# A recommendation tower: the third 12500-row table moves from one-hot picking to the gather queue, and the engines' orders are rewritten

## The chip, the cores and the metric

The kernel runs on one core of a Trainium2 chip. The metric is the device time of one execution in microseconds; lower is better. "Own time" below is the time of the one execution that the profiler recorded.

## The reference, cut to what matters

512 samples have 50 categorical fields. Field f of a sample picks one row of 16 floats out of table f. Ten of the picked tables have 1000 rows, thirteen have 1250, and the larger ones 12500 or 125000. The 50 rows of a sample are multiplied with each other (a 50x50 Gram matrix of which the 1225 products above the diagonal are kept), 16 dense values are appended, and three layers follow.

```
e = stack([tbl_f[ids[:, f]] for f in range(50)], axis=1)     # 512 x 50 x 16
z = einsum('bid,bjd->bij', e, e)[:, I, J]                    # 1225 pairs, I < J
h = concatenate([z, dense_ctx], axis=1)                      # 512 x 1241
h = maximum(h @ W_top1 + b_top1, 0)                          # 512 x 512
h = maximum(h @ W_top2 + b_top2, 0)                          # 512 x 256
y = h @ W_top3                                               # 512 x 1
```

## The kernel before, in words

**Two ways to fetch a row.** 24 fields (those with the largest tables) are gathered: GpSimd issues indirect DMAs from one loop (L340 to L345), each of which fetches 128 rows. The batch is worked in 16 steps of 32 samples; a step needs six gathers, so there are 96, in order of the steps, all in one queue and with nothing between them. The other 26 fields are picked on chip. The table lies in SBUF; VectorE or ScalarE makes a one-hot matrix (128x512) from the ids (`one_hot`), TensorE multiplies the table by it, and VectorE masks the result to the right one of 8 rows (`mask`). Each float32 table is split beforehand in two parts (`hi` on ScalarE, the rest `lo` on VectorE), so each one-hot is used by two matmuls. A table of 1000 or 1250 rows (23 fields, `SMALL`) needs one such pair of matmuls (L422, L423), some with a few extra rows (L435, `extra_rows`). A table of 12500 rows (3 fields, `MIDS`) needs 12 pairs (L450, L452, `mid_part`), 12 one-hots (9 on VectorE, 3 on ScalarE), a 768 KB load and its own split into two parts. Masked results of up to six fields are folded together by 16 matmuls (`add_up`, L478); ScalarE then puts them into `xt` (`place_sums`).

**Turning.** What the gathers bring lies sample-major and must be turned: `turn_step(k)` (L492, 24 small matmuls into the one buffer `tr`) waits for all six gathers of step k and for `tr` to be free; ScalarE copies it to `xt` (`place_left`, L697).

**The steps.** For step k VectorE (`spread`, L908, five instructions) and ScalarE (`lay_out`, L750, three) lay `xt` out as a block-diagonal `bd`; TensorE multiplies (`multiply`, L592, L597, L603); VectorE and ScalarE take the products out (`take`). For steps 8 to 15 the turn of step k is the first thing that TensorE does in step k, so that VectorE's and ScalarE's laying out of step k can start only after it. Steps 0 to 7 are turned ahead of their step.

**The first layer** is worked in seven chunks of steps (`CHUNKS`: steps 0-1, 2-3, 4-7, 8-11, 12-13, 14, 15). `top1(c, start, stop)` does the blocks start to stop of the 13 blocks of chunk c. Chunks 2 and 3 are done with split operands, three matmuls for a block (L526 to L528); the others with plain float32 (L515, L519). Then ScalarE copies the result (`copy_h1`, L758), TensorE transposes it (`turn(c)`, L537), VectorE applies the ReLU (`relu_h1`), and `top2` (L551) is the second layer. `last`, `turn_y` and `lay_y` make the outputs.

**What sets the order.** Every engine's order is written out by hand. TensorE's dictionaries `middle[k]` (between the turn and the multiply of step k) and `after[k]` (behind the multiply) place the pieces of `top1`, `turn` and `top2` among the steps; ScalarE and VectorE have such dictionaries too. SP issues nearly all plain loads in one queue, among them a roundtrip of the split ids through DRAM (`scratch`, L360 to L365) on which the one-hots from the third field on depend. After the picking, `keep_busy(8)` (L610) runs matmuls whose result is not used.

Of the kernel before, what the change touches and what calls it, by code (L numbers as in the profile page):

```python
# [32 lines left out]
PICKED = FIELDS - GATHERED  # L33
# [3 lines left out]
MIDS, MID = 3, 12500  # L37
# [4 lines left out]
TABS = SMALL + EXTRAS // 4  # L42
assert EXTRAS == 16 and LONGS % 4 == 1
# [28 lines left out]
GATHERS = STEPS * PER_STEP_GATHERS  # L72
# [41 lines left out]
def field_order(sizes):  # L114

    order = sorted(range(len(sizes)), key=lambda f: (-sizes[f], f))
    return sorted(order[GATHERED:], key=lambda f: (sizes[f], f)) + order[:GATHERED]
# [52 lines left out]
def build(nc, table, idx, picked_ids, mid_ids, tabs_in, mids_in, const_in, rest_in, w1_in, w2_in, b2_in,  # L170
# [4 lines left out]
    with ExitStack() as ctx:  # L175
# [8 lines left out]

        ids = sb("ids", [P, 2, GATHERS], i32)
        rows = sb("rows", [P, GATHERS], i32)
# [6 lines left out]
        NM = (MIDS + 1) * BATCH // P  # L193
# [95 lines left out]
        turned, xt_ready = sem("turned"), sem("xt_ready")  # L289
        bd_low, bd_high, h1_added = sem("bd_low"), sem("bd_high"), sem("h1_added")  # L290
# [57 lines left out]
        def _(sp):  # L348
# [32 lines left out]
            sp.dma_start(mid_low.rearrange("(p x) -> p x", x=NM), qm8[QUAD:P, :]).then_inc(qm_written, 16)  # L381
# [16 lines left out]
            sp.wait_ge(mid_lo_ready, 3)  # L398
            load_mid(2)
# [10 lines left out]
        def _(pe):  # L410
# [73 lines left out]
            def turn_step(k):  # L484

                if k:
                    pe.wait_ge(xt_ready, k)
                pe.wait_ge(gathered[k], 16 * PER_STEP_GATHERS)
# [5 lines left out]
                mm.then_inc(turned, 1)  # L494

            def top1(c, start=0, stop=K1):
# [12 lines left out]
                for k in range(start, stop):  # L509
# [103 lines left out]
            for pair in range(PICKED // 2 - 1):  # L613
# [36 lines left out]
        def _(act):  # L650
            act.dma_start(pid[:, :], picked_ids).then_inc(pid_here, 16)
            act.dma_start(mid[:, :], mid_ids).then_inc(mid_here, 16)
            act.dma_start(const[:, :], const_in).then_inc(const_here, 16)
            for i in range(2):
                act.dma_start(tabs[:, TAB_PARTS[i], :], tabs_in[:, TAB_PARTS[i], :]).then_inc(tabs_here[i], 16)

# [36 lines left out]
            def place_left(k):  # L693
# [3 lines left out]
                nc.scalar.copy(xt[:, k, :, PICKED:FIELDS], src).then_inc(xt_ready, 1)  # L697
# [24 lines left out]
            for n in range(SMALL):  # L722
                if n == 19:
                    place_left(0)
# [8 lines left out]
            for n in range(SMALL, HOTS):  # L733
                m, c = divmod(n - SMALL, CHUNKS_OF)
                if n in (26, 30, 42, 54):
                    place_left([26, 30, 42, 54].index(n) + 1)
# [34 lines left out]
            def relu_h2t():  # L771
# [25 lines left out]
        def _(dve):  # L797
# [8 lines left out]
            dve.wait_ge(mid_here, 16)  # L806
            nc.vector.tensor_scalar(qm32[:, 0, :], mid[:, :], 3, None, ALU.logical_shift_right).then_inc(mid_split, 1)
            nc.vector.tensor_scalar(qm32[:, 1, :], mid[:, :], LOW - 1, None, ALU.bitwise_and).then_inc(mid_split, 1)
            dve.wait_ge(mid_split, 2)
            nc.vector.tensor_copy(qm16[:, :], qm32[:, 0, :]).then_inc(qm_ready, 1)  # L810
            nc.vector.tensor_copy(qm8[:, :], qm32[:, 1, :]).then_inc(qm_ready, 1)
# [60 lines left out]
            for g in range(SMALL):  # L872
# [12 lines left out]
                if g == 1:  # L885
                    mask(0)
                if g >= SMALL - 3:
                    rest_of_mid(0, g - SMALL + 3)
            for n in range(SMALL, HOTS):
# [3 lines left out]
                if m < 2 and c == 3:  # L893
                    mask(SMALL - 3 + 2 * m)
                if m == 2 and c == 3:
                    mask(SMALL + 1, 1)
                if c % 4 == 3 and m + 1 < MIDS:
                    rest_of_mid(m + 1, c // 4)
            mask(SMALL + 2, 1)
            dve.wait_ge(small_ready, len(BATCHES))  # L900

# [58 lines left out]
            def take(k):  # L960
# [6 lines left out]
                for half in range(2):  # L967
# [5 lines left out]
            middle = {8: [(relu_h1, 0)], 9: [(relu_h1, 1)], 14: [(relu_h1, 3), (lay_y, 1)], 15: [(relu_h1, 4), (last, 2)]}  # L973
            after = {2: [(split_w1, 0)], 3: [(split_w1, 1)], 4: [(split_w1, 2)], 5: [(split_w1, 3)], 6: [(split_w1, 4)],
                     7: [(split_w1, 5, 6, 7)], 8: [(split_w1, 8, 9, 10)], 9: [(split_w1, 11, 12)], 10: [(last, 0)],
                     11: [(relu_h1, 2), (lay_y, 0)], 12: [(last, 1)],
# [84 lines left out]
```

## Time and profile before

| | us |
|---|---|
| median of 3 runs | 158.88 |
| the three runs | 157.16, 158.88, 161.77 |
| own time of the profiled execution | 157.12 |
| its span, first to last instruction | 155.3 |

Views of the profile used below: the page's first part (busy time of each engine), stretches (busy time of each engine between two moments), and timelines (start, duration, engine, line, operation, operands and count, and in brackets the idle time before it with what ended it). All moments are us from the start of the span. L12 is line 12 of the kernel before. Durations of matmuls in a timeline are longer than the distance from one to the next, since they overlap.

### The profile page before, as it was taken

The page shows a single profiled execution, that of the slowest core. Times are in us where ns is not written, and L with a number is a line of the kernel's source. Part 1 is how long each engine was busy: PE and PEld are TensorE (multiplying, and loading weights), DVE is VectorE, ACT ScalarE, POOL GpSimd, SP SyncE. Part 2 cuts the span into 40 slices and gives each one's busy share as a digit, 9 for nine tenths or more (in the row PEclk, how much of TensorE's full clock was granted, in tenths as well). Part 3 has the DMA queues.
Part 4 walks back from the last instruction along what each step waited for, and adds up shares of the span by engine and source line. Part 5 has one row for each costly group of instructions (what it writes and reads, how often), then busy time and mean ns, then how long its engine had stood idle before and what let it go on. Part 6 is the DMA issues. An engine that isn't in the chain of part 4 may idle for free.

```text
span 155.3 us, 4867 instructions
## 1 busy us (share of the span) xinstructions
PE 133.8 (86%) x2048; PEld 86.0 (55%) x2048; DVE 94.4 (61%) x229; ACT 78.7 (51%) x175; POOL 96.2 (62%) x100
## 2 busy tenths in 40 slices
PE   0093797969979999798999979599989998999994
PEld 0091444445566756495554537477767774555554
DVE  2366699669999990196998674763343330507152
ACT  2173898399566853196796653651423041324110
POOL 1777777777787877777777777777777770000000
PEclk9999699999999999999999999869999999999999
DMA  4939999699791000000000000000000000000000
GB/s 131 306 85 349 289 389 362 222 336 420 229 319 21 6 6 10 7 11 11 11 11 11 6 11 6 13 9 11 6 11 8 12 11 2 0 4 0 4 0 1
DMA packets 8951, 14.18 MB, mean 91 GB/s; under 512 B 3041, under 2 KB 5857, under 8 KB 8674
## 3 DMA queue, kind: packets, MB, share of 16 engines
q1 hardware_dynamic: 5138, 12.39, 23.0%
q0 software_dynamic: 3072, 0.79, 4.8%
q10 hardware_dynamic: 720, 0.70, 1.3%
q8 instruction: 16, 0.26, 0.7%
q14 instruction: 5, 0.04, 0.1%
HBM read 13.84 MB, written 0.03 MB: 89 GB/s over the span
## 4 chain that ended last, share of the span: by engine, by line
PE 76%; DMA 8%; DVE 8%; issue 4%; ACT 3%; ACTq 0%; DVEq 0%
PE h1p L519 9%; PE gram L592 7%; PE h2p L551 6%; PE gram L450 6%; PE h1p L526 5%; PE gram L452 5%; PE h1p L528 4%; PE h1p L527 4%; DMA scratch<-qh 4%; PE gram L422 4%; PE h2p L519 4%; PE tr L492 3%; DMA z<-scratch 3%; PE gram L597 3%; PE h1tp L537 3%
## 5 line engine op out<-in xcount | busy, mean ns | idle before, releaser
L343 POOL DMA_INDIRECT emb<-in_table,rows x96 | 95.9, 999 | 31.9 <-issue 28.9
L908 DVE TENSOR_SCALAR bd<-xt,const 128x200 f32<-128x200 f32 x80 | 22.2, 344 | 18.4 <-ACT xt L697 17.3
L833 DVE SCALAR_TENSOR_TENSOR masked<-z,const,gram 128x1024 f32<-128x1024 uint8 (+1 forms) x13 | 15.5, 1194 | 10.5 <-PE gram L435 9.3
L750 ACT ACTIVATE bd<-xt,const 128x200 f32<-128x200 f32 x48 | 18.6, 453 | 1.1 <-PE gram L603 0.2
L592 PE MATMUL gram<-bd,xt 128*32 128x80 f32 x512 | 16.4, 237 | 1.8 <-DVE bd L908 1.8
L592 PEld LDWEIGHTS gram<-bd,xt 128*32 128x32 f32 x512 | 12.1, 112 | 10.6 <-DVE bd L908 5.4
L519 PE MATMUL h1p<-w,z 128*64 128x512 f32 (+1 forms) x72 | 15.5, 604 | 1.2 <-ACT z L765 0.8
L690 ACT ACTIVATE onehot<-apart 128x512 fp32r<-128x512 f32 x20 | 12.6, 632 | 6.3 <-PE gram L452 4.9
L422 PE MATMUL gram<-onehot,hi 128*128 128x512 f32 x23 | 11.6, 505 | 4.2 <-DVE onehot L852 2.5
L697 ACT COPY xt<-tr 128x96 f32<-128x96 f32 x16 | 3.9, 242 | 22.4 <-PE tr L492 22.4
L597 PE MATMUL gram<-bd,xt 128*32 128x24 f32 (+1 forms) x512 | 14.6, 187 | 0.0
L597 PEld LDWEIGHTS gram<-bd,xt 128*32 128x32 f32 x512 | 13.9, 109 | 0.1
L610 PE MATMUL h2p<-const 128*128 128x128 f32 x32 | 5.8, 356 | 7.4 <-DMA const<-in_const 7.4
L526 PE MATMUL h1p<-w_hi,z_lo 128*128 128x512 f32 x26 | 11.2, 431 | 1.1 <-ACT h L758 1.1
L852 DVE TENSOR_SCALAR onehot<-qm,const 128x512 fp32r<-128x512 uint16 x27 | 11.3, 477 | 0.0
L450 PE MATMUL gram<-onehot,hi 128*128 128x512 f32 x24 | 10.0, 416 | 0.9 <-DVE onehot L852 0.9
L528 PE MATMUL h1p<-w_hi,z_hi 128*128 128x512 f32 x26 | 10.2, 394 | 0.0
L527 PE MATMUL h1p<-w_lo,z_hi 128*128 128x512 f32 x26 | 10.2, 392 | 0.0
L422 PEld LDWEIGHTS gram<-onehot,hi 128*128 128x128 f32 x23 | 4.9, 211 | 9.4 <-issue 4.1
L423 PE MATMUL gram<-onehot,lo 128*128 128x512 f32 x23 | 9.9, 431 | 0.0
L551 PE MATMUL h2p<-w,h1t 128*128 128x256 f32 (+1 forms) x32 | 9.5, 444 | 0.1
L840 DVE TENSOR_TENSOR w_lo<-w,w_hi 128x512 fp32r<-128x512 f32 x13 | 8.6, 694 | 1.7 <-ACT w_hi L717 1.3
(103 smaller groups left out, 233.8 us busy)
## 6 DMA issues: line engine op xcount, KB each, us to landing
bd<-in_mids SPq DMA_DIRECT2D x3, 768.0 KB, 6.5
emb<-in_table,rows POOLq DMA_INDIRECT x96, 2.4
z<-scratch SPq DMA_DIRECT2D x2, 768.0 KB, 6.3
w<-in_w SPq DMA_DIRECT2D x1, 1536.0 KB, 11.3
w<-in_w SPq DMA_DIRECT2D x1, 1280.0 KB, 8.6
w<-in_tabs SPq DMA_DIRECT2D x4, 256.0 KB, 5.9
w<-in_w SPq DMA_DIRECT2D x2, 512.0 KB, 3.6
z<-scratch SPq DMA_DIRECT2D x1, 640.0 KB, 7.6
```

The lines of the kernel that those rows point to most:

```text
L343: pool.indirect_dma_start(out=emb[:, k, u, h * DIM:(h + 1) * DIM], out_offset=None, in_=table[:, :], in_offset=bass.IndirectOffsetOnAxis(a ...
L422: nc.tensor.matmul(pick[:, g % 4, :], hi[:, g, :], onehot[:, g % NOH, :], start=True, stop=False)
L450: nc.tensor.matmul(pick[:, g % 4, :], mid_hi[m][:, c, :], onehot[:, n % NOH, :], start=c == 0, stop=False)
L519: mm = nc.tensor.matmul(h1_of[c][n * w:n * (w + 1), :], z_of(c)[:, k, :], w1[:, k, :], start=k < ways, stop=k + ways >= K1 - spare)
L526: nc.tensor.matmul(h1p[:, :], of_lo, w1_hi[:, k, :], start=k == 0, stop=False)
L527: nc.tensor.matmul(h1p[:, :], of_hi, w1_lo[:, k, :], start=False, stop=False)
L528: mm = nc.tensor.matmul(h1p[:, :], of_hi, w1_hi[:, k, :], start=False, stop=k == K1 - 1)
L551: mm = nc.tensor.matmul(h2p[0:n, 0:H2], h1t[:, i % 2, m, 0:n], w2[:, m, :], start=m == 0, stop=m == MS - 1)
L592: nc.tensor.matmul(pairs_at(k, b, QUAD * t)[:, :, 0:SET], xt[:, k, b, SET * t:SET * t + QUAD], moving[:, :, SET * t:SET * (t + 1)], start= ...
L597: nc.tensor.matmul(pairs_at(k, b, QUAD * q)[:, :, SET:SET + n], xt[:, k, b, SET * t:SET * t + QUAD], moving[:, :, SET * t + c:SET * t + c ...
L750: cp = nc.scalar.mul(bd[:, k % NBD, o, :, :], xt[:, k, :, 0:FIELDS], const[:, C_MASK + o:C_MASK + o + 1])
L908: cp = nc.vector.tensor_scalar(bd[:, k % NBD, o, :, :], xt[:, k, :, 0:FIELDS], const[:, C_MASK + o:C_MASK + o + 1], None, ALU.mult)
```

## The change

- The third table of 12500 rows is no longer picked. Its field becomes the last one in the order of fields and is gathered, by four indirect DMAs for all 512 samples. They stand in GpSimd's loop behind the gathers of step 2 and ahead of those of step 3. So there are 100 gathers.
- `turn_alone` turns that field once for all steps (8 small matmuls), within the first 12500-row field's picking; ScalarE's `place_alone` copies it. `turn_step(3)`, and both engines' first laying out, wait for that.
- Of the picking, 24 matmuls, 12 one-hots, an `extra_rows`, three splits and a 768 KB load go.
- The turns move: steps 0 and 1 to pairs 7 and 9, step 2 into the first 12500-row field, step 4 into the second, step 5 behind step 0, step 6 behind step 3, step 7 behind step 5.
- In the steps, pieces of `top1`, `turn`, `top2`, `last`, `relu_h1` and `split_w1` are placed anew. Every step from 8 to 15 now has a piece of `top1` between its turn and its multiply. `top1(2, ...)` waits for `h1_copied` 1 and no longer 2 (chunk 1's result lies in another buffer), and for each block of `w1_lo` by itself.
- SP issues the roundtrip of the split ids ahead of two table loads; the ids of the 12500-row fields are loaded and split later.

```
@@ constants
-PICKED = FIELDS - GATHERED
+ALONE = 1
+PICKED = FIELDS - GATHERED - ALONE
-MIDS, MID = 3, 12500
+MIDS, MID = 2, 12500
-GATHERS = STEPS * PER_STEP_GATHERS
+UNITS_ALONE = LOCALS // QUAD
+GATHERS = STEPS * PER_STEP_GATHERS + UNITS_ALONE * HALVES
+ALONE_AFTER = 2
@@ GpSimd
             for k in range(STEPS):
+                if k == ALONE_AFTER + 1:
+                    for u in range(UNITS_ALONE):
+                        for h in range(HALVES):
+                            n = STEPS * PER_STEP_GATHERS + u * HALVES + h
+                            pool.indirect_dma_start(
+                                out=alone[:, u, h * DIM:(h + 1) * DIM], out_offset=None, in_=table[:, :],
+                                in_offset=bass.IndirectOffsetOnAxis(ap=rows[:, n:n + 1], axis=0)).then_inc(alone_gathered, 16)
@@ SP
-            load_tabs(2)
-            load_tabs(3)
             sp.wait_ge(qh_ready, 1)
...
             sp.dma_start(small_bytes.rearrange("a (p x) -> p a x", p=P), qh8[:, :, :]).then_inc(scratch_ready, 16)
+            load_tabs(2)
+            load_tabs(3)
...
-            sp.wait_ge(mid_lo_ready, 3)
-            load_mid(2)
@@ TensorE
-                        mid_part(g - SMALL)
+                        mid_part(g - SMALL, between={6: [(turn_step, 2)], 10: [(turn_alone,)]})
...
+                if k == ALONE_AFTER + 1:
+                    pe.wait_ge(alone_ready, 1)
...
+            def turn_alone():
+
+                pe.wait_ge(xt_ready, ALONE_AFTER + 1)
+                pe.wait_ge(alone_gathered, 16 * UNITS_ALONE * HALVES)
+                for u in range(UNITS_ALONE):
+                    for q in range(SIDES):
+                        own = slice(QUAD * q, QUAD * (q + 1))
+                        mm = nc.tensor.matmul(tr[own, QUAD * u:QUAD * (u + 1)], alone[own, u, :],
+                                              const[own, C_ID + QUAD * q:C_ID + QUAD * (q + 1)], start=True, stop=True)
+                mm.then_inc(alone_turned, 1)
...
-                        pe.wait_ge(h1_copied, c)
+                        pe.wait_ge(h1_copied, 1 if c == 2 else c)
...
-                    for part in PIECES:
-                        if k == part.start and c == SPLIT[0]:
-                            pe.wait_ge(w1_lo_ready, part.stop)
+                    if c == SPLIT[0]:
+                        pe.wait_ge(w1_lo_ready, k + 1)
...
-            for pair in range(PICKED // 2 - 1):
+            for pair in range(PICKED // 2):
...
-                if pair in (5, 7, 9):
-                    turn_step((pair - 5) // 2)
+                if pair in (7, 9):
+                    turn_step((pair - 7) // 2)
             turn_step(3)
-            pe.wait_ge(masked_ready, PICKED // 2 - 2)
-            mid_part(1)
+            pe.wait_ge(masked_ready, PICKED // 2 - 1)
+            mid_part(1, between={4: [(add_up, 3)], 9: [(turn_step, 4)]})
             extra_rows(SMALL + 1)
-            turn_step(4)
-            mid_part(2, between={4: [(add_up, 3)], 8: [(turn_step, 5)]})
-            extra_rows(SMALL + 2)
...
             middle = {2: [(top1, 0, 0, 2)], 3: [(top1, 0, 2, 4)], 4: [(top1, 0, 4, 6)], 5: [(top1, 0, 6, 8)],
-                      6: [(top1, 0, 8)], 8: [(turn, 0), (top1, 1, 8)], 10: [(top2, 0)], 11: [(top1, 2, 9, 12)],
-                      12: [(top1, 3, 3, 6)], 13: [(top1, 3, 8, 11)], 14: [(top1, 4, 4, 8)],
-                      15: [(turn, 4), (top1, 5, 0, 8)]}
-            after = {0: [(turn_step, 6)], 4: [(turn_step, 7)], 6: [(top1, 1, 0, 4)], 7: [(top1, 1, 4, 8)],
-                     8: [(top1, 2, 0, 4), (turn, 1)], 10: [(top1, 2, 4, 9), (turn_y, 0)],
-                     11: [(top1, 2, 12), (turn, 2), (top1, 3, 0, 3)], 12: [(top2, 1), (top1, 3, 6, 8)],
-                     13: [(top1, 3, 11), (turn_y, 1), (top1, 4, 0, 4), (turn, 3)], 14: [(top1, 4, 8), (top2, 2)],
+                      6: [(top1, 0, 8)], 8: [(top1, 1, 8)], 9: [(top1, 2, 3, 6)], 10: [(top1, 2, 8, 10)], 11: [(top1, 2, 10)],
+                      12: [(top1, 3, 4, 7)], 13: [(top1, 3, 10)], 14: [(top1, 4, 6, 10)], 15: [(top1, 5, 0, 8)]}
+            after = {0: [(turn_step, 5)], 3: [(turn_step, 6)], 5: [(turn_step, 7)], 6: [(top1, 1, 0, 4)],
+                     7: [(top1, 1, 4, 8), (turn, 0)], 8: [(top1, 2, 0, 3), (turn, 1)], 9: [(top2, 0), (top1, 2, 6, 8)],
+                     10: [(turn_y, 0)], 11: [(turn, 2), (top1, 3, 0, 4)], 12: [(top2, 1), (top1, 3, 7, 10)],
+                     13: [(turn_y, 1), (turn, 3), (top1, 4, 0, 6)], 14: [(top1, 4, 10), (top2, 2), (turn, 4)],
...
@@ ScalarE (order of the steps)
-            after = {1: [(place_left, 6)], ...
+            after = {0: [(place_left, 5)], 1: [(split_w1, 0)], 2: [(split_w1, 1)], 3: [(place_left, 6), (split_w1, 2)],
+                     4: [(split_w1, 3)], 5: [(place_left, 7), (split_w1, 4)], 6: [(copy_h1, 0), (split_w1, 5, 6)],
+                     7: [(split_w1, 7)], 8: [(copy_h1, 1), (split_w1, 8)], 9: [(split_w1, 9, 10)], 10: [(split_w1, 11, 12)],
+                     11: [(copy_h1, 2)], 13: [(copy_h1, 3)], 14: [(copy_h1, 4)],
...
@@ VectorE (order of the steps)
-            middle = {8: [(relu_h1, 0)], 9: [(relu_h1, 1)], 14: [(relu_h1, 3), (lay_y, 1)], 15: [(relu_h1, 4), (last, 2)]}
+            middle = {8: [(relu_h1, 0)], 9: [(relu_h1, 1)], 10: [(last, 0)], 13: [(last, 1)], 15: [(last, 2), (relu_h1, 4)]}
...
```

## Rows read from the trace of the kernel before

**Rows 1.** The page's first part: busy us, share of the span, count.

```profile
span 155.3 us, 4867 instructions
...
PE 133.8 (86%) x2048; PEld 86.0 (55%) x2048; DVE 94.4 (61%) x229; ACT 78.7 (51%) x175; POOL 96.2 (62%) x100
```

**Rows 2.** A stretch with the third 12500-row field: length, busy us of PE, PEld, DVE, ACT, POOL.

```profile
48.00:63.40 15.40, 15.36 (x140) 10.11 (x138) 9.77 (x20) 8.96 (x18) 12.05 (x12) 1.00 0.07 7
```

**Rows 3.** TensorE's timeline, the picking, up to the first multiply.

```profile
14.74 0.76 PE L422 MATMUL gram<-onehot,hi 128*128 128x512 f32 x1 [2.46 <-DVE onehot L852]
...
32.45 0.39 PE L492 MATMUL tr<-const,emb 32*32 32x32 f32 x24 [1.20 <-ACT xt L697]
...
55.49 0.50 PE L450 MATMUL gram<-onehot,hi 128*128 128x512 f32 x1
...
57.53 1.50 PE L478 MATMUL h1p<-masked,const 128*32 128x384 f32 x16
...
61.03 0.39 PE L492 MATMUL tr<-const,emb 32*32 32x32 f32 x24
...
63.75 0.39 PE L435 MATMUL gram<-onehot_b,lo 32*128 32x512 f32 x1
...
67.54 0.35 PE L592 MATMUL gram<-bd,xt 128*32 128x80 f32 x8
```

**Rows 4.** TensorE's timeline, the steps.

```profile
93.44 0.47 PE L526 MATMUL h1p<-w_hi,z_lo 128*128 128x512 f32 x1 [1.11 <-ACT h L758]
...
99.04 0.35 PE L592 MATMUL gram<-bd,xt 128*32 128x80 f32 x8 [1.84 <-DVE bd L908]
...
100.58 3.44 PE L551 MATMUL h2p<-w,h1t 128*128 128x256 f32 x8
...
108.98 0.39 PE L492 MATMUL tr<-const,emb 32*32 32x32 f32 x24
109.30 0.50 PE L526 MATMUL h1p<-w_hi,z_lo 128*128 128x512 f32 x1
...
111.57 0.35 PE L592 MATMUL gram<-bd,xt 128*32 128x80 f32 x8
...
112.64 0.50 PE L526 MATMUL h1p<-w_hi,z_lo 128*128 128x512 f32 x1
...
114.28 0.66 PE L537 MATMUL h1tp<-const,h 128*128 128x128 f32 x4 [0.68 <-ACT h L758]
...
133.24 1.94 PE L519 MATMUL h1p<-w,z 128*64 128x512 f32 x8
...
138.05 1.99 PE L551 MATMUL h2p<-w,h1t 128*128 128x256 f32 x8
139.97 0.39 PE L492 MATMUL tr<-const,emb 32*32 32x32 f32 x24
140.29 0.66 PE L537 MATMUL h1tp<-const,h 128*128 128x128 f32 x4
```

**Rows 5.** GpSimd's timeline: gathers 1, 26, 41, 72 and 96 of 96.

```profile
3.43 1.07 POOL L343 DMA_INDIRECT emb<-in_table,rows  x1 [2.99 <-DVE rows L799]
...
35.99 1.20 POOL L343 DMA_INDIRECT emb<-in_table,rows  x1 [0.30 <-issue]
...
57.65 1.18 POOL L343 DMA_INDIRECT emb<-in_table,rows  x1 [0.30 <-issue]
...
97.43 0.95 POOL L343 DMA_INDIRECT emb<-in_table,rows  x1 [0.30 <-issue]
...
127.39 0.94 POOL L343 DMA_INDIRECT emb<-in_table,rows  x1 [0.30 <-issue]
```

**Rows 6.** The tile that the gathers write: from issue to landing.

```profile
DMA to landing us min/median/max: 2.2/2.4/6.9
```

**Rows 7.** ScalarE's timeline around the copy of chunk 2's first layer.

```profile
113.09 0.33 ACT L769 CAST z_hi<-gram 128x208 fp32r<-128x208 f32 x1 [0.48 <-PE gram L603]
113.64 0.58 ACT L758 COPY h<-h1p 128x512 f32<-128x512 f32 x1 [0.22 <-PE h1p L528]
```

More of the change, by code:

```diff
@@ L41 @@
 EXTRAS = LONGS + MIDS
-TABS = SMALL + EXTRAS // 4
-assert EXTRAS == 16 and LONGS % 4 == 1
+TABS = SMALL + (EXTRAS + 3) // 4
+MID_IDS = 4
+assert LONGS % 4 == 1 and MIDS + 1 <= MID_IDS
 QUAD = 32
@@ L116, in field_order @@
     order = sorted(range(len(sizes)), key=lambda f: (-sizes[f], f))
-    return sorted(order[GATHERED:], key=lambda f: (sizes[f], f)) + order[:GATHERED]
+    many = GATHERED + ALONE
+    return sorted(order[many:], key=lambda f: (sizes[f], f)) + order[:many]
 def w1_rows(order):
@@ L185, in build @@
         ids = sb("ids", [P, 2, GATHERS], i32)
+        alone = sb("alone", [P, UNITS_ALONE, HALVES * DIM])
         rows = sb("rows", [P, GATHERS], i32)
@@ L192, in build @@
         qh8 = sb("qh8", [P, 2, NF], u8)
-        NM = (MIDS + 1) * BATCH // P
+        NM = MID_IDS * BATCH // P
         mid = sb("mid", [P, NM], i32)
@@ L655, in _ @@
                 act.dma_start(tabs[:, TAB_PARTS[i], :], tabs_in[:, TAB_PARTS[i], :]).then_inc(tabs_here[i], 16)
+                if i == 0:
+                    act.dma_start(mid[:, :], mid_ids).then_inc(mid_here, 16)
             def tables(i):
@@ L696, in place_left, with place_alone @@
                 src = tr[:, 0:STEP_ROWS].rearrange("p (b f) -> p b f", f=GATHERED)
-                nc.scalar.copy(xt[:, k, :, PICKED:FIELDS], src).then_inc(xt_ready, 1)
+                nc.scalar.copy(xt[:, k, :, PICKED:PICKED + GATHERED], src).then_inc(xt_ready, 1)
+            def place_alone():
+                act.wait_ge(alone_turned, 1)
+                src = tr[:, 0:LOCALS].rearrange("p (k b) -> p k b", b=STEP)
+                nc.scalar.copy(xt[:, :, :, FIELDS - 1], src).then_inc(alone_ready, 1)
             def place_sums(t):
@@ L734, in _ @@
                 m, c = divmod(n - SMALL, CHUNKS_OF)
-                if n in (26, 30, 42, 54):
-                    place_left([26, 30, 42, 54].index(n) + 1)
+                if n in (26, 30, 34, 42):
+                    place_left([26, 30, 34, 42].index(n))
+                if n == 38:
+                    place_alone()
                 if n in ON_ACT:
@@ L791, in _ @@
                     lay_out(k + 1)
+                for stage, *what in middle.get(k, []):
+                    stage(*what)
                 take(k)
@@ L805, in _, with split_mid_ids @@
             nc.vector.tensor_copy(qh8[:, :, :], qh32[:, :, :]).then_inc(qh_ready, 1)
[L806 to L811, printed above, removed]
+            def split_mid_ids():
+                dve.wait_ge(mid_here, 16)
+                nc.vector.tensor_scalar(qm32[:, 0, :], mid[:, :], 3, None, ALU.logical_shift_right).then_inc(mid_split, 1)
+                nc.vector.tensor_scalar(qm32[:, 1, :], mid[:, :], LOW - 1, None, ALU.bitwise_and).then_inc(mid_split, 1)
+                dve.wait_ge(mid_split, 2)
+                nc.vector.tensor_copy(qm16[:, :], qm32[:, 0, :]).then_inc(qm_ready, 1)
+                nc.vector.tensor_copy(qm8[:, :], qm32[:, 1, :]).then_inc(qm_ready, 1)
             def rest_of_tables(i):
@@ L885, in _ @@
                 if g == 1:
+                    split_mid_ids()
                     mask(0)
@@ L892, in _ @@
                     one_hot(n)
-                if m < 2 and c == 3:
+                if c == 3:
                     mask(SMALL - 3 + 2 * m)
-                if m == 2 and c == 3:
-                    mask(SMALL + 1, 1)
                 if c % 4 == 3 and m + 1 < MIDS:
                     rest_of_mid(m + 1, c // 4)
-            mask(SMALL + 2, 1)
+            mask(SMALL + 1, 1)
             dve.wait_ge(small_ready, len(BATCHES))
+            dve.wait_ge(alone_ready, 1)
             def spread(k):
@@ L971, in take @@
                 rest_of_z.then_inc(z_b, 1)
-            middle = {8: [(relu_h1, 0)], 9: [(relu_h1, 1)], 14: [(relu_h1, 3), (lay_y, 1)], 15: [(relu_h1, 4), (last, 2)]}
+            middle = {8: [(relu_h1, 0)], 9: [(relu_h1, 1)], 10: [(last, 0)], 13: [(last, 1)], 15: [(last, 2), (relu_h1, 4)]}
             after = {2: [(split_w1, 0)], 3: [(split_w1, 1)], 4: [(split_w1, 2)], 5: [(split_w1, 3)], 6: [(split_w1, 4)],
-                     7: [(split_w1, 5, 6, 7)], 8: [(split_w1, 8, 9, 10)], 9: [(split_w1, 11, 12)], 10: [(last, 0)],
-                     11: [(relu_h1, 2), (lay_y, 0)], 12: [(last, 1)],
+                     7: [(split_w1, 5, 6)], 8: [(split_w1, 7)], 9: [(split_w1, 8, 9)], 10: [(split_w1, 10, 11, 12), (lay_y, 0)],
+                     11: [(relu_h1, 2)], 13: [(lay_y, 1), (relu_h1, 3)],
                      15: [(lay_y, 2), (relu_h1, 5), (relu_h1, 6), (last, 3), (relu_h2t,), (lay_y, 3, 4)]}
@@ L1002, with by_gather @@
     ids = np.asarray(inputs["ids"])
-    mine = ids.reshape(LOCALS, GROUPS, FIELDS)[..., order[PICKED:]].transpose(0, 2, 1).reshape(-1, GROUPS)
+    mine = ids.reshape(LOCALS, GROUPS, FIELDS)[..., order[PICKED:]]
     starts = np.cumsum([0] + [sizes[f] for f in order[PICKED:-1]]).astype(np.int32)
-    begin = np.repeat(np.tile(starts, LOCALS)[:, None], GROUPS, axis=1)
-    def by_gather(rows):
-        return rows.reshape(STEPS * UNITS, QUAD, SIDES, HALVES).transpose(2, 1, 0, 3).reshape(P, -1)
+    begin = np.broadcast_to(starts, mine.shape)
+    def by_gather(of_field):
+        many = of_field[..., :GATHERED].transpose(0, 2, 1).reshape(STEPS * UNITS, QUAD, SIDES, HALVES)
+        one = of_field[..., GATHERED].reshape(UNITS_ALONE, QUAD, SIDES, HALVES)
+        return np.concatenate([many, one]).transpose(2, 1, 0, 3).reshape(P, -1)
     idx = np.ascontiguousarray(np.stack([by_gather(mine), by_gather(begin)], axis=1)).astype(np.int32)
@@ L1014 @@
         ids.reshape(LOCALS, GROUPS, FIELDS)[..., order[:PICKED]].transpose(2, 1, 0))
-    mid_ids = np.ascontiguousarray(picked_ids[SMALL - 1:].reshape(P, -1))
+    mid_ids = picked_ids[SMALL - 1:]
+    mid_ids = np.concatenate([mid_ids, np.repeat(mid_ids[-1:], MID_IDS - len(mid_ids), axis=0)]).reshape(P, -1)
     picked_ids = np.ascontiguousarray(picked_ids[:SMALL].reshape(P, -1))
```

17 lines of the change are left out of this document (7 added, 10 removed).

## The prediction

> **What bounds the kernel now.** I read the busy shares first: TensorE is busy 86% of a span of 155.3 us, nobody else over 62% [rows 1]. Then I looked for who keeps TensorE waiting, stage by stage. In the stretch that holds the third 12500-row field TensorE is busy 15.36 of 15.40 us [rows 2], so what is taken out of it is at first taken from the end. In the steps TensorE has a few stalls, not many. So today TensorE sets the time. The reader should then look at GpSimd. Its 62% hides something: between two gathers stand 0.30 us of issue each time, so from the first gather at 3.43 to the 96th at 127.39 that queue never rests [rows 5]. Its pitch, where nothing disturbs it, is (127.39 - 97.43) / 24 = 1.248 us, 7.49 us for the six gathers of a step. It is not on the path today: the 72nd gather (the last of step 11) starts at 97.43 and lands a median 2.4 us later [rows 6], at 99.8, and step 11 is turned at 108.98 [rows 4], a slack of 9.1 us. The 96th lands about 129.8 and step 15 is turned at 139.97, a slack of 10.2. The change makes this queue longer and the rest shorter, so the question is which of the two slacks runs out.
>
> **The picking stage.** The third field's picking runs from 55.49 to about 64.1 [rows 3], 8.6 us. In it stand an add_up of 1.4 us and a turn of 0.3 us, which stay. So 6.9 us go. turn_alone has 8 small matmuls where a turn has 24, 0.2 to 0.3 us: net 6.6. Two stalls can go besides. TensorE waited 2.46 us for the first one-hots that need the DRAM roundtrip, which is now issued ahead of 512 KB of tables; it can gain nothing or the whole 2.46. I take 1.3, half, since VectorE has a mask and the ids' split to do there too. And TensorE waited 1.20 us in turn_step(1) for ScalarE's copy of step 0's turn; the turns now stand two pairs later. Between 0 and 1.2, I take 1.2, as nothing else is behind ScalarE there. The rest behind the picking (last mask, last add_up, ScalarE's copy, first laying out) stays. The first multiply moves from 67.54 to 67.54 - 6.6 - 1.3 - 1.2 = 58.4, between 61 and 57.
>
> **The steps, if only TensorE counted.** Up to step 11 three losses go: 1.11 us in which chunk 2's first block waited for ScalarE's copy of chunk 1 (another buffer, now not waited for), 1.84 us ahead of the multiply of step 9, which now has 9 matmuls ahead of it, and the slow clock behind them, in which eight matmuls of top2 took 3.44 us against 1.99 later [rows 4], 1.45. Three matmuls of chunk 2 move ahead of the turn of step 11 (0.7). Step 11 would be turned at 108.98 - 9.1 - 1.1 - 1.8 - 1.5 + 0.7 = 96.2, 12.8 us earlier than now.
>
> **The gathers.** All steps from 3 on stand behind four more gathers, 4 x 1.248 = 5.0 us. The 76th gather takes the 72nd's place as the last of step 11: 97.43 + 5.0 + 2.4 = 104.8. Something comes back. From the 26th to the 41st gather the queue takes 21.66 us for 15, against 18.72 at the plain pitch [rows 5]: 2.9 us more, while VectorE makes the one-hots of the 12500-row fields. By the kernel's code 29 VectorE one-hots lie there and 9 go, so 0.9 us; the bounds are 0 and 2.9. Step 11 has all its rows at 103.9, not before. That is 7.7 us later than TensorE could use them. Whatever the stages before gain or lose within those 7.7 us doesn't matter. In the last stretch ahead of it, step 10 holds only a turn (0.32), six matmuls (1.5), a multiply (1.07) and a small turn_y (0.3), 3.3 us, against 7.49 of its successor's gathers: TensorE stands idle about 4 us just ahead of step 11, if it came to step 10 on time.
>
> The Trainium skill, in "SBUF — State Buffer", section "SBUF: two separate sides", says that GpSimd can't write descriptors while VectorE runs an instruction in a mode that takes both ports, and stays blocked until that ends. The trace agrees where the one-hots are (2.9 us over 15 gathers). Taken at its word for VectorE's laying out too, it would let the later gathers fall behind as well, which is a rival below.
>
> **From the turn of step 11 to that of step 15.** Pieces, from [rows 4]: a turn 0.32; nine split matmuls 109.30 to 111.57, 2.27; a multiply 1.07; four blocks of a 64-sample chunk 1.87 (1.94 shown); top2 1.92; a transposing turn 0.59. Step 11: 0.32 + 2.27 + 1.07, then a wait: turn(2) now stands right behind the multiply, and ScalarE first takes the second half of the products (0.45 us behind the multiply's end, row at 113.09) and then copies for 0.58 [rows 7], so 1.3 us idle where 0.68 was; then 0.59 and 12 matmuls, 2.9: 8.4. Step 12: 0.32 + 2.27 + 1.07 + 1.92 + 2.2 = 7.8. Step 13: 0.32 + 2.27 + 1.07 + 0.3 + 0.2 + 0.59 + 3.2 = 8.0. Step 14: 0.32 + 1.87 + 1.07 + 0.9 + 1.92 + 0.59 = 6.7. Sum 30.9 (today 139.97 - 108.98 = 31.0). The queue needs 4 x 7.49 = 30.0 for the same steps, so behind step 11 TensorE is again the later of the two, by about 0.9 us, and no further wait for gathers is due.
>
> **The clock.** Behind the idle 1.11 and 1.84 us at 93 and 99, top2's eight matmuls ran at the lower of TensorE's two levels (1.2 against 2.4 GHz) at a price of 1.45 us [rows 4]. The wait ahead of step 11 is as long, and what follows is on the path: I add 1.5. Bounds 0 and 3.
>
> **The end.** From the turn of step 15 to the end are 155.3 - 139.97 = 15.3 us. turn(4), 0.59 [rows 4], moves ahead of that turn; VectorE's work for step 15 stays behind it, so I count 0.4: 14.9.
>
> **Sum.** 103.9 + 30.9 + 1.5 + 14.9 = 151.2 us of span. The profiled execution's own time is 1.8 over its span, so 153.0 against 157.12, 4.1 us less (2.6%). That execution is at the lower edge of the three runs (157.16 to 161.77), the median is 1.8 above it. I add half of that and predict 153.9 as a median.
>
> **Rivals.** *The queue doesn't bind.* Then all 12.8 us arrive, and span 142.5, as a median about 145. Against it: for step 11 at 96.2 the 76 gathers would need a pitch of (96.2 - 2.4 - 3.4) / 75 = 1.205, under the shortest seen. Chance 5%. *The queue binds and the clock stays up*, or idle time is shared out among steps: 1.5 less, median 152.4. For it: TensorE's waits before step 11 may come as several short ones. 22%. *TensorE's new order has more waits behind step 11*, or a second slow stretch (the 1.3 us ahead of turn(2) directly follows the first): 3 us more, median 157. For it: the first layer's copies now stand directly behind their multiplies. 18%. *Slower: the queue is slowed by VectorE.* The steps start 9 us earlier, so 35 gathers up to step 11 (the 42nd to the 76th) lie beside VectorE's laying out. If they had the pitch of the one-hot stage, 21.66 / 15 = 1.444, and not 1.283 as today (57.65 to 97.43 are 31 gathers), step 11 would come 35 x 0.16 = 5.6 us later, and the median is 159.5, just over now. It decides from 4.1 us on, a pitch of 1.40. Against it: today VectorE's laying out lies beside exactly these gathers and costs 0.035 a gather. 5%.
>
> **Numbers.** The forecast has 50%. The range of 8 in 10: from under the full-clock rival to the one with more waits, 150 to 158. A measurement here tells about 2% from no change, which is 155.7 and 162.1. Faster: 5 + 22 + 43 of the forecast's 50 + 1 = 0.71; within: 0.25; slower by over 2%: 0.04.
>
> **What would show it.** Right: the turn of step 11 (and those of steps 9 and 10) waits for a gather's landing, the 76th gather starts near 101.5, the 100th near 131.5, the first multiply is near 58, and the distance from the turn of step 11 to the end is about 47 us. Slow matmuls right behind the turn of step 11 show the clock term. Wrong: turns that find their rows landed, a pitch well off 1.25 to 1.3, a first multiply later than 66, or step 15's turn ending a wait for gathers of its own.

## The result, and the profile after

| us | before | after |
|---|---|---|
| median | 158.03 (4 runs, 157.16 to 161.77) | 153.89 (4 runs, 153.06 to 154.10) |
| own time of the profiled execution | 157.12 | 153.74 |
| its span | 155.3 | 151.9 |

The ratio is 0.9715, with a 95% interval of 0.9664 to 0.9766: faster, by 2.3 to 3.4% (the quotient of the two medians above is 0.974). The ratios here leave out slow executions, those over 1.5% above the fastest of their kernel, as the 161.77 is.

The page of the changed kernel first, its busy shares and the start of the chain that ended last:

```profile
span 151.9 us, 4819 instructions
...
PE 129.4 (85%) x2038; PEld 81.9 (54%) x2038; DVE 87.3 (57%) x216; ACT 73.2 (48%) x167; POOL 99.3 (65%) x104
...
POOL 50%; PE 27%; issue 16%; DMA 3%; DVE 2%; ACT 1%
```

The same line on the page of the kernel before:

```profile
PE 76%; DMA 8%; DVE 8%; issue 4%; ACT 3%; ACTq 0%; DVEq 0%
```

Against [rows 1] TensorE lost 4.4 us of busy time, more than the 3.4 by which the span fell. The chain that ended last now runs through GpSimd for half of the span, though its busy share is only 65%, and no longer through TensorE for 76%; the 0.3 us of issue between two gathers is in the chain as well, under "issue". A queue without gaps can be the bound at such a busy share. It need not be: the kernel before has the same queue without gaps, and there TensorE is the bound.

TensorE's timeline of the changed kernel; the brackets hold the idle time before an instruction and what ended it:

```profile
12.99 0.50 PE L434 MATMUL gram<-onehot,hi 128*128 128x512 f32 x1 [1.77 <-DVE onehot L886]
...
41.41 0.50 PE L462 MATMUL gram<-onehot,hi 128*128 128x512 f32 x1 [0.88 <-DVE onehot L886]
...
59.08 0.35 PE L616 MATMUL gram<-bd,xt 128*32 128x80 f32 x8
...
73.68 0.39 PE L506 MATMUL tr<-const,emb 32*32 32x32 f32 x24 [1.83 <-DMA emb<-in_table,rows]
...
88.78 0.39 PE L506 MATMUL tr<-const,emb 32*32 32x32 f32 x24
...
96.38 0.39 PE L506 MATMUL tr<-const,emb 32*32 32x32 f32 x24 [0.53 <-DMA emb<-in_table,rows]
...
104.20 0.55 PE L506 MATMUL tr<-const,emb 32*32 32x32 f32 x24 [4.31 <-DMA emb<-in_table,rows]
...
105.27 0.63 PE L551 MATMUL h1p<-w_lo,z_hi 128*128 128x512 f32 x1
...
108.81 0.50 PE L616 MATMUL gram<-bd,xt 128*32 128x80 f32 x8
...
111.20 0.66 PE L561 MATMUL h1tp<-const,h 128*128 128x128 f32 x4 [0.91 <-ACT h L785]
...
137.14 0.39 PE L506 MATMUL tr<-const,emb 32*32 32x32 f32 x24
```

The reader is to see three things. The first multiply is at 59.08, 8.5 us earlier than [rows 3] had it. Three turns (L506) wait for gathered rows, 1.83 us for step 7, 0.53 for step 10 and 4.31 for step 11 (104.20, where [rows 4] had 108.98 and no wait); the turn of step 9 (88.78) waits for nothing. And behind the long wait the split matmuls (L550 to L552) last 0.63 us, 0.43 apart, where the usual is 0.39 and 0.23: the lower level of the clock (the granted clock is 0.50 from 104.2 to 109.5). The turn of step 15, at 137.14, waits for nothing again.

GpSimd's timeline of the changed kernel, gathers 1, 26, 41, 76 and 100 of 100:

```profile
3.53 1.08 POOL L357 DMA_INDIRECT emb<-in_table,rows  x1 [3.09 <-DVE rows L831]
...
36.98 1.15 POOL L357 DMA_INDIRECT emb<-in_table,rows  x1 [0.30 <-issue]
...
57.42 0.95 POOL L357 DMA_INDIRECT emb<-in_table,rows  x1 [0.30 <-issue]
...
101.75 0.97 POOL L357 DMA_INDIRECT emb<-in_table,rows  x1 [0.30 <-issue]
...
131.88 0.94 POOL L357 DMA_INDIRECT emb<-in_table,rows  x1 [0.30 <-issue]
```

The 76th, the last of step 11, starts at 101.75 and step 11 is turned 2.45 us later.

### The profile page after: what moved, and what is told of

Same layout as the page of the kernel before. It is cut to its first block, busy times and chain, and to the rows that moved or that the text cites. A ratio compares the mean times of both kernels' runs of the same rounds, so it can differ in the third digit from the quotient of the medians.

```text
span 151.9 us, 4819 instructions
## 1 busy us (share of the span) xinstructions
PE 129.4 (85%) x2038; PEld 81.9 (54%) x2038; DVE 87.3 (57%) x216; ACT 73.2 (48%) x167; POOL 99.3 (65%) x104
## 4 chain that ended last, share of the span: by engine, by line
POOL 50%; PE 27%; issue 16%; DMA 3%; DVE 2%; ACT 1%
POOL emb L357 47%; PE h1p L544 4%; PE h2p L575 4%; PE h1p L550 3%; PE h1p L552 3%; PE h1p L551 3%; POOL alone L351 3%; PE gram L616 2%; PE h1tp L561 2%; DMA emb<-in_table,rows 2%; DMA ids<-in_idx 1%; PE tr L506 1%; PE gram L544 1%; DVE bd L942 1%; ACT h L785 1%
## 5 line engine op out<-in xcount | busy, mean ns | idle before, releaser
L942 DVE TENSOR_SCALAR bd<-xt,const 128x200 f32<-128x200 f32 x80 | 21.1, 331 | 23.9 <-ACT xt L718 23.1
L867 DVE SCALAR_TENSOR_TENSOR masked<-z,const,gram 128x1024 f32<-128x1024 uint8 (+1 forms) x12 | 14.8, 1233 | 8.4 <-PE gram L447 7.0
L621 PE MATMUL gram<-bd,xt 128*32 128x24 f32 (+1 forms) x512 | 14.8, 189 | 0.0
L434 PE MATMUL gram<-onehot,hi 128*128 128x512 f32 x23 | 11.7, 510 | 3.0 <-DVE onehot L886 1.8
L711 ACT ACTIVATE onehot<-apart 128x512 fp32r<-128x512 f32 x17 | 10.7, 631 | 4.1 <-PE gram L464 2.9
L550 PE MATMUL h1p<-w_hi,z_lo 128*128 128x512 f32 x26 | 12.1, 465 | 0.0
L506 PE MATMUL tr<-const,emb 32*32 32x32 f32 x384 | 6.4, 197 | 6.7 <-DMA emb<-in_table,rows 6.7
L1003 DVE TENSOR_TENSOR z_lo<-gram,z_hi 128x208 fp32r<-128x208 f32 x16 | 5.8, 373 | 9.4 <-ACT z_hi L794 8.3
L552 PE MATMUL h1p<-w_hi,z_hi 128*128 128x512 f32 x26 | 10.9, 421 | 0.0
L506 PEld LDWEIGHTS tr<-const,emb 32*32 32x32 f32 x384 | 4.7, 109 | 11.5 <-issue 10.8
L551 PE MATMUL h1p<-w_lo,z_hi 128*128 128x512 f32 x26 | 10.9, 418 | 0.0
L634 PEld LDWEIGHTS h2p<-const 128*128 128x128 f32 x32 | 5.4, 261 | 6.2 <-DMA const<-in_const 6.2
## 6 DMA issues: line engine op xcount, KB each, us to landing
w<-in_w SPq DMA_DIRECT2D x1, 1536.0 KB, 11.4
```

The source lines that it names most:

```text
L434: nc.tensor.matmul(pick[:, g % 4, :], hi[:, g, :], onehot[:, g % NOH, :], start=True, stop=False)
L506: mm = nc.tensor.matmul(tr[own, QUAD * u:QUAD * (u + 1)], emb[own, k, u, :], const[own, C_ID + QUAD * q:C_ID + QUAD * (q + 1)], start=True ...
L550: nc.tensor.matmul(h1p[:, :], of_lo, w1_hi[:, k, :], start=k == 0, stop=False)
L551: nc.tensor.matmul(h1p[:, :], of_hi, w1_lo[:, k, :], start=False, stop=False)
L552: mm = nc.tensor.matmul(h1p[:, :], of_hi, w1_hi[:, k, :], start=False, stop=k == K1 - 1)
L621: nc.tensor.matmul(pairs_at(k, b, QUAD * q)[:, :, SET:SET + n], xt[:, k, b, SET * t:SET * t + QUAD], moving[:, :, SET * t + c:SET * t + c ...
```

## The experiments

"Span" is that of the profiled execution; times are medians, ratios are against the kernel before on the same chip.

**1. Half the queue.**

```
-   for h in range(HALVES): ... out=emb[:, k, u, h*DIM:(h+1)*DIM], in_=table[:, :]
+   for h in range(1): ...      out=emb[:, k, u, :], in_=table.rearrange("(r two) d -> r (two d)", two=2)[:, :]
+   rows >>= 1                                                                  # one VectorE instruction
```

> The changed kernel, but each indirect DMA fetches two neighbouring rows of a table at once (128 bytes in place of 64), so that 52 gathers stand where 100 did; the second half of each pair is another row than the reference wants, so the values of the gathered fields differ. Theory (the gather queue sets the time): no turn waits for a landing, step 11 is turned near 96.5, the span is 142 to 144.5 us. Rival (TensorE's order or the clock sets it, the wait for the gathers hides it): the span stays within 1.5 us of 151.9.

Measured: span 143.9, 145.74 us (144.93 to 146.52), ratio 0.925 (0.9165 to 0.9336). There are 50 gathers, not 52, and no turn waits for a landing. TensorE's timeline of this kernel: the first block of chunk 2, the multiply of step 9 and the top2 behind it, the turn of step 11, its first split matmul and the turn of step 15:

```profile
84.67 0.51 PE L551 MATMUL h1p<-w_hi,z_lo 128*128 128x512 f32 x1
...
90.00 0.35 PE L617 MATMUL gram<-bd,xt 128*32 128x80 f32 x8
...
91.06 1.99 PE L576 MATMUL h2p<-w,h1t 128*128 128x256 f32 x8
...
97.60 0.39 PE L507 MATMUL tr<-const,emb 32*32 32x32 f32 x24
99.00 0.50 PE L551 MATMUL h1p<-w_hi,z_lo 128*128 128x512 f32 x1 [1.01 <-DVE w_lo L877]
...
129.15 0.39 PE L507 MATMUL tr<-const,emb 32*32 32x32 f32 x24
```

With the first multiply almost where the change has it (59.21), step 11 is turned at 97.60 and not at 104.20, 1.1 us later than expected. The queue and the slow clock behind its wait cost the changed kernel 8.0 us of span. Behind the turn of step 11 the next bound shows: TensorE waits 1.0 us, until 99.00, for VectorE's split of the weights.

**2. Four gathers more.**

```
+   for n in range(4): indirect_dma_start(out=spare[:, n, :], ..., ap=rows[:, n:n + 1])   # ahead of step 3
```

> The changed kernel with four more gathers ahead of step 3, whose rows nobody uses (104 in all). Theory: the whole 5.0 us arrive at the turn of step 11 (109.2 in place of 104.2) and at the end, span near 156.9. Rival (queue only just touches the path): less than 2.5 us arrive.

Measured, in one execution: span 157.5, 159.3 us, 5.6 us of span more. Its turns of steps 11 and 15:

```profile
109.70 0.54 PE L512 MATMUL tr<-const,emb 32*32 32x32 f32 x24 [4.02 <-DMA emb<-in_table,rows]
...
142.74 0.39 PE L512 MATMUL tr<-const,emb 32*32 32x32 f32 x24
```

109.70 against 104.20, 5.5 us: the four gathers arrive whole. The 80th gather, the last of step 11 here, starts at 106.58, 4.83 us behind the changed kernel's 76th, 1.21 for each of the four; the other 0.7 us is its landing, 3.1 us after its start and not 2.45.

**3. The same four gathers in the kernel before.**

> The kernel before with four more gathers ahead of step 3, whose rows nobody uses. Theory (9 us of slack in the queue before the change): no turn waits for a landing, the time is the same within 1%, the span within 0.8 us of 155.3. Rival (gathers cost by themselves): up to 5 us more.

Measured: 157.79 us (10 runs), ratio 1.0029 (0.9975 to 1.0084). No turn waits for a landing. The span of its profiled execution is 156.6, over the 0.8 that was allowed, but its first turns are already over 1 us later than in [rows 3] (33.94 for 32.45), long before a gather counts. From the first multiply to the end it has 87.6 us, the kernel before 87.8. So the four gathers cost nothing there that the runs could tell (the interval allows 1.3 us), and 5 us in the changed kernel.

**4. TensorE kept busy ahead of step 11.**

```
-   10: [(turn_y, 0)]
+   10: [(turn_y, 0), (busy_there, 14)]        # 14 unused 128x128 matmuls into h1tp
```

> The changed kernel with 14 unused 128x128 matmuls (3.5 us) in TensorE's idle time ahead of the turn of step 11. Clock theory: the slow stretch behind that turn goes, turn at 104.2 as before, the span is 1.5 to 2.1 us shorter (149.8 to 150.4). Rival (the slow stretch is hidden by what waits behind it): the span stays within 0.5 us.

Measured: span 149.6, 151.95 us (151.39 to 153.14), ratio 0.9676 (0.9592 to 0.9761). TensorE's timeline:

```profile
100.00 0.38 PE L639 MATMUL h1tp<-const 128*128 128x128 f32 x1
...
104.36 0.39 PE L506 MATMUL tr<-const,emb 32*32 32x32 f32 x24 [0.98 <-DMA emb<-in_table,rows]
104.69 0.50 PE L550 MATMUL h1p<-w_hi,z_lo 128*128 128x512 f32 x1
105.02 0.40 PE L551 MATMUL h1p<-w_lo,z_hi 128*128 128x512 f32 x1
...
134.80 0.39 PE L506 MATMUL tr<-const,emb 32*32 32x32 f32 x24
```

The turn is where it was, the split matmuls behind it last 0.39 again and not 0.63. From the turn of step 11 to that of step 15 are 134.80 - 104.36 = 30.4 us, where the changed kernel has 137.14 - 104.20 = 32.9. So in that execution the slow stretch cost 2.5 us, all of it on the path, and the rival, that it is hidden, falls: the span is 2.3 us shorter, just beyond the 1.5 to 2.1 expected. The price isn't fixed; experiment 12 has another execution of the changed kernel, where it is 1.6. The intervals of the two ratios overlap, so the gain in time is not told apart by the timed runs.

**5. Real work in that gap.**

```
PE:  -  10: [(turn_y, 0)]     11 middle: [(top1, 2, 10)]   11: [(turn, 2), (top1, 3, 0, 4)]
     +  10: [(turn_y, 0), (top1, 2, 10)]   11 middle: [(turn, 2)]   11: [(top1, 3, 0, 4)]
ACT: -  10: [(split_w1, 11, 12)], 11: [(copy_h1, 2)]
     +  10: [(split_w1, 11, 12), (copy_h1, 2)]
```

> The changed kernel with real work in TensorE's idle time ahead of the turn of step 11: chunk 2's last three blocks move there, ScalarE's copy goes behind step 10, and the transposing turn(2) stands between turn and multiply of step 11. Theory: the slow stretch and the 0.9 us ahead of turn(2) go, about 1.2 us of waiting for step 11's laying out come, TensorE is then ahead of the queue again, and the turn of step 15 waits for the 100th gather, at about 134.3; span 149.1. Rival (work moved ahead of a wait brings nothing more than unused work there did): 149.6 or more, as with the unused matmuls, with the turn of step 15 not waiting for its gather.

Measured: span 149.5, 153.37 us (151.27 to 155.01), ratio 0.9803 (0.9684 to 0.9922). The timed runs don't show it better than the change, and the profiled one is the fastest of four. Its timeline:

```profile
102.15 0.50 PE L550 MATMUL h1p<-w_hi,z_lo 128*128 128x512 f32 x1 [1.38 <-DVE w_lo L874]
...
104.78 0.39 PE L506 MATMUL tr<-const,emb 32*32 32x32 f32 x24 [0.31 <-DMA emb<-in_table,rows]
...
106.84 0.35 PE L616 MATMUL gram<-bd,xt 128*32 128x80 f32 x8 [1.03 <-DVE bd L942]
...
134.46 0.39 PE L506 MATMUL tr<-const,emb 32*32 32x32 f32 x24
```

The span is 0.4 over the theory's 149.1 and 0.1 under the rival's bound: real work brought no more than unused matmuls. The moved blocks waited 1.4 us for VectorE's split of the weights (102.15), and the multiply of step 11, with less ahead of it, 1.0 us for its laying out. Both kinds of filling end at 134.5 to 134.8 for the turn of step 15. The 100th gather would allow 134.4 there; whether step 15 would now wait for it can't be told, since both come together.

**6 and 7. One edit, in both kernels.** Chunk 2 waits for h1_copied 1 and not 2 (added to the kernel before; undone in the changed one).

> The kernel before with one edit of the change: chunk 2 waits for h1_copied 1 and not 2. Theory (TensorE sets the time there): 1.1 us less, and up to 2.6 where the slow stretch behind step 9 goes too. Rival: the stall ahead of step 9's multiply takes it up, less than 0.5 us.

> The changed kernel with the same edit undone: chunk 2 waits for h1_copied 2. Theory: the queue has slack to give here, TensorE comes 1 us later to step 9 or 10 and waits 1 us less ahead of step 11; the turn of step 11 stays at 104.2 and the span within 0.5 us of 151.9. Rival (the edit is worth the same as in the kernel before): 1.1 us more.

Measured: added, ratio 1.0006 (0.9953 to 1.0059), 158.05 us, nothing. The two waits of TensorE in its steps 9 and 10:

```profile
99.81 0.35 PE L592 MATMUL gram<-bd,xt 128*32 128x80 f32 x8 [1.98 <-DVE bd L908]
...
104.93 0.35 PE L592 MATMUL gram<-bd,xt 128*32 128x80 f32 x8 [1.59 <-DVE bd L908]
```

The theory fell, the rival holds: nearly all of the 1.1 us went into the next waits. Step 9's multiply waits 2.0 us for VectorE, and step 10's, which waited for nothing before, 1.6 us. The slow clock behind step 9 was gone, but it had stood beside VectorE's laying out of step 10, so its absence gave next to nothing. (The span of this profiled execution is 156.3, with its first multiply 1.5 us later than in [rows 3]; from there to the end it has 87.3 us for 87.8, so 0.5 us of the two losses did arrive in it.)

Undone in the changed kernel: 153.79 us, span 151.8, ratio 0.9787 (0.9703 to 0.9871), against 151.9 the same. The 1.1 us are idle again at 87.12 and gone by step 11:

```profile
87.12 0.47 PE L550 MATMUL h1p<-w_hi,z_lo 128*128 128x512 f32 x1 [1.11 <-ACT h L785]
...
104.50 0.55 PE L506 MATMUL tr<-const,emb 32*32 32x32 f32 x24 [4.22 <-DMA emb<-in_table,rows]
```

Only where they went was other than expected: the wait ahead of step 11 is 4.22 us and hardly shrank, the 0.53 ahead of step 10 went, and step 11's rows themselves came 0.3 later.

**8. SP's old order in the changed kernel.**

> The changed kernel with SP's old order: the two table loads go ahead of the roundtrip of the ids. Theory: the first multiply comes about 1 us later (60 in place of 59.1), and the turn of step 11 and the end don't move (span 151.9 within 0.6), since 7 us of slack lie between. Rival (front gains reach the end): the span grows by what the first multiply does.

Measured, in one execution: span 152.8, 154.63 us. It stands between the two: 0.9 us more, with the first multiply at 60.25, 1.2 later. But the first multiply's delay is not what carried it. The turn of step 11 still waits for its rows (2.37 us, at 106.36), because the 76th gather started 1.1 us later (the 41st already did by 1.2) and landed 3.5 us after its start. The end is later by less than that turn, as its slow stretch was shorter: 31.7 us from there to the turn of step 15, for 32.9. One execution can't tell whether the order of the loads slowed the gathers or something else in it did.

**9 and 10. The two halves of the change.** The new order of the steps in the kernel before; and the table's move with the old order.

```
order_only:  kernel before + middle/after of PE, ACT, DVE as changed (turns of steps 6, 7 where they were), both finer waits
table_only:  changed kernel - the same, turns of steps 5, 6, 7 as in the change
```

> The kernel before (three tables picked, 96 gathers, its old front) with the change's new order of the steps and its two finer waits alone. Theory (PE and queue meet at step 11, each worth most of the other): the first multiply stays near 67.5 to 68.5, step 11 is turned near 106 without a wait and at full clock, the span is 150.5 to 152. Rival (the table's move carries the gain): the span stays above 154.

> The changed kernel with the old order of the steps and the old waits, steps 5 to 7 turned as in the change: the table's move and the front alone. Theory: TensorE needs its rows at about 100.5, so step 11 is still turned at 104.2, after an idle time of 3 to 4 us and with a slow stretch behind; the old order has as much work behind it (46.3 us) and the slow stretch 2 more: span 152 to 153.5. Rival (all 8.5 us of the earlier first multiply arrive): span near 147.

Measured: order_only 154.51 us (154.14 to 155.09), span 152.6, ratio 0.975 (0.9689 to 0.9811). The order of the steps alone brings 2.5%, nearly what the whole change brings. Its first multiply, the turn of step 11, the block behind it and the turn of step 15:

```profile
67.80 0.35 PE L591 MATMUL gram<-bd,xt 128*32 128x80 f32 x8
...
106.13 0.39 PE L492 MATMUL tr<-const,emb 32*32 32x32 f32 x24
107.53 0.50 PE L525 MATMUL h1p<-w_hi,z_lo 128*128 128x512 f32 x1 [1.01 <-DVE w_lo L839]
...
137.81 0.39 PE L492 MATMUL tr<-const,emb 32*32 32x32 f32 x24
```

No wait for rows, 0.39 us for a turn: TensorE comes to step 11 at 106.13, and the 72nd gather, the last of that step, had started at 97.29. The span is 0.6 over the range expected: the wait for VectorE's weights (1.01) that experiment 1 had shown was not in my count.

table_only: 156.73 us (154.38 to 157.36), span 154.9. Its four executions don't agree: one took 154.38 us (span 152.6, in the range expected), as little as order_only, and three 156.71 to 157.36; the profiled one is of the three. So the time gives no verdict, neither against the kernel before nor against order_only; only the rival, a span near 147, is out. The trace shows where this execution waited, a step earlier than expected:

```profile
99.20 0.54 PE L506 MATMUL tr<-const,emb 32*32 32x32 f32 x24 [1.98 <-DMA emb<-in_table,rows]
...
108.24 0.39 PE L506 MATMUL tr<-const,emb 32*32 32x32 f32 x24
```

With the old order step 10 is wanted first, at 97.2, and waits 1.98 us; the clock is at its lower level from about 96 to 103, and step 11 comes at 108.24, later than its rows (the 76th gather started at 103.70).

**11. The table stays picked.** As order_only, with the change's front too: three picked tables, 96 gathers.

```
pairs (7, 9): turns of steps 0, 1;  mid_part(0, between={6: turn_step(2)});  ids' roundtrip ahead of two table loads
order of the steps and waits as changed;  MIDS = 3, no field gathered alone
```

> As order_only, with the change's front as well (roundtrip of the ids ahead of two table loads, ids of the large tables later, turns two pairs later), but three tables still picked and 96 gathers. Theory: the queue has 5 us more slack than in the change and TensorE 6.3 us more work, which fills its idle time: step 11 turned near 104 without a wait and at full clock, span 148.5 to 150, below the changed kernel's. Rival (taking the third table out of the picking is what helps): above 152.

Measured: 151.20 us (150.34 to 152.44), ratio 0.9516 (0.9454 to 0.9578), span 150.6 in the slowest of its four runs. Its first multiply, turn of step 11, the block behind it, and turn of step 15:

```profile
66.18 0.35 PE L591 MATMUL gram<-bd,xt 128*32 128x80 f32 x8
...
104.22 0.39 PE L492 MATMUL tr<-const,emb 32*32 32x32 f32 x24
105.67 0.50 PE L525 MATMUL h1p<-w_hi,z_lo 128*128 128x512 f32 x1 [1.06 <-DVE w_lo L840]
...
135.88 0.39 PE L492 MATMUL tr<-const,emb 32*32 32x32 f32 x24
```

Its first multiply comes 7.1 us later than the change's, and its turn of step 11 comes at the same moment, 104.22 against 104.20, but with TensorE at work until then, so without the slow stretch. The other three executions have spans of 148.5 to 149.6, as expected. Of the versions that fetch the right rows it has the lowest median, below both kernels. It has 3.3 us less than order_only, and the intervals don't touch, so the change's front counts where the queue doesn't bind: here the first multiply is 1.6 us earlier than in order_only and the turn of step 11 1.9 us. What makes up the rest of the 3.3 the two traces don't show.

**12. The changed kernel once more, beside these.**

> The changed kernel once more, beside the other three on one chip: span 151.2 to 152.5.

Measured: 153.68 us, span 151.7, ratio 0.9676 (0.9598 to 0.9754). The interval of three_picked lies below this one's. The turns of steps 11 and 15 in this execution:

```profile
104.93 0.39 PE L506 MATMUL tr<-const,emb 32*32 32x32 f32 x24 [4.00 <-DMA emb<-in_table,rows]
...
136.93 0.39 PE L506 MATMUL tr<-const,emb 32*32 32x32 f32 x24
```

Its first multiply is at 57.81, 1.3 us earlier than in the first execution, and that reaches neither the turn of step 11 nor the end. From turn to turn are 32.0 us, 1.6 over the 30.4 at full clock.

## Why the prediction came out, point by point

- **The queue binds at step 11: shown** by experiments 1, 2 and 3. 76th gather predicted from 101.5, measured 101.75; turn of step 11 predicted 103.9, measured 104.20. The share of the queue's slowness that goes with nine one-hots was put at 0.9 us. From the 26th to the 41st gather are now 20.44 us for [rows 5]'s 21.66, and the 76th comes 4.32 us behind the old 72nd, 0.67 under four plain pitches. That VectorE's one-hots cause it was argued, not tested. The traces fit it: in the changed kernel the last of these one-hots ends at 50.8, and the gathers from 51.18 to 61.17 follow each other by 1.25; and in the kernel before a gather takes 1.48 at 53.19, when the large loads are over (the DMA share is 0.06 from 48 to 58) and one-hots are being made.
- **The first multiply:** 58.4 predicted, 59.08 measured. The start of the third field's picks came 1.75 us earlier (1.3 counted), the fifth chunk of the first large table 2.2 (43.62 before, 41.41 after; 2.5 counted), and the third table's removal is worth 6.25 (6.6 counted). None of it matters for the end, as said: in experiment 12 the first multiply is 1.3 us earlier and the end is the same within 0.2.
- **TensorE's own time for step 11** was mis-sized: 96.2 predicted, 97.6 in experiment 1. "Three losses go" held in the new order: there chunk 2's first block (84.67) and the multiply of step 9 (90.00) wait for nothing, and top2 takes 1.99. In the old order it doesn't hold one by one: experiment 6 took two of the three away and the next waits took up nearly all. The 1.4 us are elsewhere. 0.8 is the later first multiply (59.2 for 58.4), and 0.6 is in the steps, 38.4 us from the first multiply to the turn of step 11 where 37.8 were counted. 0.3 of that is the turn of step 5, which the sum for the picking kept there though it moved behind step 0; the rest is open. The 1.0 us of waiting for split weights, behind the turn of step 11, was not counted either. All of this lay under the queue's wait. It would have shown only had the queue not bound: that rival's span was put at 142.5, and the half queue has 143.9.
- **The turns of steps 9 and 10** were named as waiting. Step 10 waited 0.53, step 9 not at all. Step 7 waited 1.83 and was overlooked; by step 11 it cost nothing, for in experiment 4 that wait was 0.35 and step 11 was turned at 104.36 all the same.
- **From step 11 to step 15** 30.9 were counted, 30.4 measured at full clock (experiment 4). No further wait for gathers was right.
- **The clock** is the term of the sum that was mis-sized most: 1.5 taken, 2.5 measured in the profiled execution, inside its bounds, and 1.6 in that of experiment 12. The 1.45 was the price of eight matmuls of top2 alone. Here the slow stretch takes in the turn, nine split matmuls (4.13 us from the first to the multiply, for 2.28 in experiment 4) and the start of the multiply.
- **The end** 14.9 counted, 14.8 measured.
- **The sum** for the profiled execution was 153.0 of time, 0.7 under the 153.74 measured: the turn of step 11 0.3 later, the clock 1.0 more, the way to step 15 and the end 0.6 less. That the median agrees to 0.01 (153.9 and 153.89) is luck: the allowance of 0.9 for the median over the profiled execution turned out to be 0.15 and made up for that.
- **The rival of a queue slowed by VectorE** is ruled out here: from 57.42 to 101.75 are 35 gathers, a pitch of 1.267. The rule of the Trainium skill behind it ("SBUF — State Buffer", section "SBUF: two separate sides") fits the slower gathers beside the one-hots; beside VectorE's laying out the trace shows next to nothing of it, 0.02 us a gather.

What the prediction did not ask is which part of the change pays. Experiments 9 to 12 ran beside each other and answer for one way of adding the parts: the new order of the steps brings the ratio to 0.975, the new front with it to 0.952, and the table's move on top takes it back to 0.968 (153.68 us for 151.20), and neighbouring intervals don't overlap. There the move takes 7 us off the engine that is not the bound at step 11 (first multiply at 59.08 for 66.18) and adds 5 us to the one that is. What the move is worth in the old order stays open.

## What to carry to other kernels

Compute the slack of every gap-free queue at each point where its result is used, before shortening the engine that waits for it: here the queue had 9 us of slack at step 11 and got 5 us longer, and of 11.4 us of span that the half queue shows could be gained, 3.4 arrived. Moving work from a busy engine to a queue pays only up to the point where they meet; past it the idle engine cost twice here, by the wait and by the slow clock behind it. A stall is a loss only if the next wait doesn't take it up: remove it alone, and look where the time goes.

## What the runs showed of the hardware that was not expected

The clock's price differed between executions with nearly the same wait. After 4.31 us idle nine split matmuls came 0.43 us apart and not 0.23, and 2.5 us were lost; after 4.00 us idle (experiment 12) the turn still ran at full speed and 1.6 us were lost. Shorter idle times were followed by the lower level too: in table_only, behind 1.36 us (to 89.98) and 1.92 (to 95.67), the granted clock was 0.50 from 98 to 102, and eight matmuls of top2 took 3.63 us for the usual 1.99. With 14 unused matmuls in the gap and 0.98 us of idle time left (experiment 4), the clock stayed at 2.4 GHz.

A gather of 128 rows took as long with 128 bytes a row as with 64: in experiment 1 the 41st starts at 57.21 and the 50th at 68.47, 1.25 us each, the pitch of the other kernels.
